# Two-layer graph network: edge groups of 128 instead of 256 as the unit of the window tables

## The diff under test

The tables are now by groups of 128 edges: 782 groups and 48 crossings make 830, and a step takes two of them, which may belong to different windows, so 416 steps. TensorE reads one packed word a step (the two column parities and whether any window begins) and has one branch; behind it a loop of two looks at each half. VectorE does the same with a table of ends. In `attend`, TensorE now waits for the clip of the step after before it opens a window, and no longer waits for a clip in other steps. The weights Wq, Wk and Wv are loaded at the end of `embed`, and Wq and Wk are balanced in `aggregate`, no more at the start of `dense`. The tables of `prepare` become longer: seven blocks of 128 groups in place of four of 256-edge groups.

```diff
-    GE = G * P
-    GROUPS = -(-E // GE)
+    GROUPS = -(-E // P)
     U = 8
-    ITERS = -(-(GROUPS + WINDOWS - 1) // U)
+    ITERS = -(-(GROUPS + WINDOWS - 1) // (G * U))
     STEPS = ITERS * U
-    TCH = -(-(STEPS + U) // P)
+    CHUNKS = STEPS * G
+    TCH = -(-(CHUNKS + U) // P)
...
+                        then(nc.vector.tensor_tensor(begin_t[:, :], new_t[:, 0:TS:2], new_t[:, 1:TS:2], ALU.max))
+                        then(nc.vector.scalar_tensor_tensor(begin_t[:, :], begin_t[:, :], 2.0, par[:, 1:TS:2], ALU.mult, ALU.add))
+                        then(nc.vector.scalar_tensor_tensor(begin_t[:, :], begin_t[:, :], 2.0, par[:, 0:TS:2], ALU.mult, ALU.add))
+                        then(nc.vector.tensor_scalar(begin_t[:, :], begin_t[:, :], float(D), None, ALU.mult))
+                        then(nc.vector.memset(end_t[:, 0:1], 0))
+                        then(nc.vector.tensor_tensor(end_t[:, 1:TS // G], new_t[:, 1:TS - 2:2], new_t[:, 2:TS:2], ALU.max))
...
# dense: the loads and the balancing leave it
-                        for k in range(2):
-                            sp.dma_start(w_st[k][:, :, :], given[k][:, :].rearrange("(c p) i -> p c i", p=P)).then_inc(w_in[k], 16)
                         load(0, 0)
                         load(1, 1)
-                        sp.wait_ge(w_split, KC)
-                        sp.dma_start(w_st[0][:, :, :], given[2][:, :].rearrange("(c p) i -> p c i", p=P)).then_inc(w_in[2], 16)
...
# embed
+                        for k, w in enumerate((Wq, Wk, Wv)):
+                            sp.dma_start(w_raw1[:, k, :, :], w[:, :].rearrange("(c p) i -> p c i", p=P)).then_inc(w1_in[k], 16)
...
# aggregate, VectorE
+                        def flush_ended(s):
+                            [ended] = load_values(mybir.EngineType.DVE, end_t, s, 1, 1)
+                            with dve.If(ended):
+                                with dve.Fori(0, G) as j:
+                                    m = s * G - 1 + j
+                                    [new] = load_values(mybir.EngineType.DVE, new_t, m, 1, 1)
+                                    with dve.If(new):
+                                        w = dve.value_load(win_t[0:1, ds(m - 1, 1)], min_val=0, max_val=WINDOWS - 1)
+                                        dve.wait_ge(ps_made, s + U)
+                                        alone(dve)
+                                        flush(w, w * WIDTH, (w & 1) * D)
...
+        def begun(engine, s):
+
+            [word] = load_values(engine, begin_t, s, 1, 7 * D)
+            return (word & D).with_bounds(min_val=0, max_val=D), ((word & (2 * D)) >> 1).with_bounds(min_val=0, max_val=D), word >> 11
...
# attend, TensorE
-                        def open_sums(s, i, u):
-                            [par] = load_values(mybir.EngineType.PE, par_t, s, 1, D)
-                            [new] = load_values(mybir.EngineType.PE, new_t, s, 1, 1)
-                            pe.wait_ge(clipped, s + 1)
-                            with pe.If(new):
-                                for a in range(2):
-                                    nc.tensor.matmul(acc[:, ds(par * 2 + a * D, ACC)], zero[0:1, 0:P], zero[0:1, 0:ACC],
-                                                     start=True, stop=False, skip_group_check=True)
-                            return par
+                        def open_sums(s, i, u, any_new):
+                            with pe.If(any_new):
+                                with pe.Fori(0, G) as j:
+                                    m = s * G + j
+                                    [new] = load_values(mybir.EngineType.PE, new_t, m, 1, 1)
+                                    with pe.If(new):
+                                        [w] = load_values(mybir.EngineType.PE, win_t, m, 1, WINDOWS - 1)
+                                        pe.wait_ge(clipped, s + 2)
+                                        for a in range(2):
+                                            nc.tensor.matmul(acc[:, ds((w & 1) * (2 * D) + a * D, ACC)], zero[0:1, 0:P], zero[0:1, 0:ACC],
+                                                             start=True, stop=False, skip_group_check=True)
...
                         def at(i, u):
-                            ended = steps(i, u, -1)
-                            if step := steps(i, u, 2):
-                                turn(*step)
+                            ended, turning = steps(i, u, -1), steps(i, u, 2)
                             if ended:
-                                par = open_sums(*ended)
-                                total(*ended, 0, par)
-                            if step := steps(i, u, 2):
-                                expand(*step)
+                                par0, par1, any_new = begun(mybir.EngineType.PE, ended[0])
+                            if turning:
+                                wins = load_values(mybir.EngineType.PE, win_t, turning[0] * G, G, WINDOWS - 1)
+                                turn(*turning)
                             if ended:
-                                total(*ended, 1, par)
+                                open_sums(*ended, any_new)
+                                total(*ended, 0, par0)
+                            if turning:
+                                expand(*turning, wins)
+                            if ended:
+                                total(*ended, 1, par1)
```

More of the change, by code:

```diff
@@ L46, in build @@
     EARLY, BATCH = 32, 4
-    assert WINDOWS * WIDTH < 1 << 15 and N <= OUTSIDE and WINDOWS == 2 * PAIRS + 1 == NB * FOURS + 1 and TS <= 512 and GROUPS <= 512 and D == 512 and ACC <= 512
+    assert WINDOWS * WIDTH < 1 << 15 and N <= OUTSIDE and WINDOWS == 2 * PAIRS + 1 == NB * FOURS + 1 and TS <= 1024 and GROUPS <= 1024 and D == 512 and ACC <= 512
     assert EARLY % BATCH == 0 and EARLY + NB <= WINDOWS <= 2 * EARLY
-    src_pad = nc.dram_tensor("src_pad", (GROUPS + 1, GE), I32).ap()
-    dst_pad = nc.dram_tensor("dst_pad", (GROUPS + 1, GE), I32).ap()
+    src_pad = nc.dram_tensor("src_pad", (GROUPS + 1, P), I32).ap()
+    dst_pad = nc.dram_tensor("dst_pad", (GROUPS + 1, P), I32).ap()
     y_d = nc.dram_tensor("y_d", (WINDOWS * P, 2 * D), F16).ap()
@@ L72, in build @@
         sums = sb(life, "sums", [P, WINDOWS * WIDTH])
[L73 to L76, removed]
+        src_t = sb(life, "src_t", [P, TS], I32)
+        rel_t = sb(life, "rel_t", [P, TS])
+        win_t = sb(life, "win_t", [1, TS], I16)
         new_t = sb(life, "new_t", [1, TS], I16)
+        begin_t = sb(life, "begin_t", [1, TS // G], I16)
+        end_t = sb(life, "end_t", [1, TS // G], I16)
         zero = sb(life, "zero", [1, D], F32R)
@@ L116, in prepare @@
                 win = sb(ctx, "win", [1, TS])
+                par = sb(ctx, "par", [1, TS], I16)
                 grp_col = sb(ctx, "grp_col", [P, TCH], I32)
                 win_col = sb(ctx, "win_col", [P, TCH])
[L119 to L123, removed]
+                eidx = sb(ctx, "eidx", [P, 2, TCH, P], I32)
+                rel = sb(ctx, "rel", [P, TCH, P])
+                idf = sb(ctx, "idf", [P, TCH, P])
+                ps_f = pb(ctx, "ps_f", [P, 1024])
+                ps_b = pb(ctx, "ps_b", [P, 1024])
                 ps_c = pb(ctx, "ps_c", [P, 512])
@@ L176, in _ @@
                         pe.wait_ge(first_f, 1)
-                        nc.tensor.matmul(ps_f[:, 0:GROUPS], ones[0:1, :], first[0:1, :], start=True, stop=True).then_inc(first_b, 1)
+                        for at in range(0, GROUPS, 512):
+                            n = min(512, GROUPS - at)
+                            last = nc.tensor.matmul(ps_f[:, at:at + n], ones[0:1, :], first[0:1, at:at + n], start=True, stop=True)
+                        last.then_inc(first_b, 1)
                         pe.wait_ge(counted, 1)
-                        nc.tensor.matmul(ps_b[:, 0:TS], ones[0:WINDOWS - 1, :], passed[0:WINDOWS - 1, :],
-                                         start=True, stop=True).then_inc(summed_b, 1)
+                        for at in range(0, TS, 512):
+                            n = min(512, TS - at)
+                            last = nc.tensor.matmul(ps_b[:, at:at + n], ones[0:WINDOWS - 1, :], passed[0:WINDOWS - 1, at:at + n],
+                                                    start=True, stop=True)
+                        last.then_inc(summed_b, 1)
                         pe.wait_ge(table_row, 1)
@@ L186, in _ @@
                         last.then_inc(cols_ps, 1)
-                        for n, (table, c) in enumerate((t, c) for t in range(2) for c in range(TCH)):
-                            if n < TCH:
-                                pe.wait_ge(masked, c + 1)
+                        for n, (table, c0) in enumerate((t, c) for t in range(2) for c in range(0, TCH, 4)):
+                            if table == 0:
+                                pe.wait_ge(masked, min(c0 + 4, TCH))
                             if n >= 2:
                                 pe.wait_ge(stored, n - 1)
```

(85 more changed lines are left out.)

80 lines of the change are left out of this document (39 added, 41 removed).

## The program it belongs to

```python
# x: (6250, 512) f32; src, dst: (100000,) int32, sorted by dst
h = relu(layernorm(x))
agg = segment_sum(h[src], dst); deg = segment_sum(1, dst)
z = relu((agg / max(deg, 1)) @ W_l.T + b_l + h @ W_r.T)
x = x + batchnorm(z) * gamma0 + beta0
h = relu(layernorm(x))
Q, K, V = h @ Wq, h @ Wk, h @ Wv                  # 8 heads of 64
score = exp(clip(sum(K[src] * Q[dst]) / 8, -5, 5))    # per edge and head
attn = segment_sum(V[src] * score, dst) / (segment_sum(score, dst) + 1e-6)
out = x + batchnorm(h + attn) * gamma1 + beta1
```

## Where the time went without the edit

| item | before |
|---|---|
| time, median of 3 runs | 3491.06 us |
| profiled execution: its time / its span | 3492.89 us / 3490.3 us |
| TensorE busy (matmul) | 2875.3 us, 82% |
| VectorE busy | 2360.0 us, 68% |
| ScalarE busy | 1584.9 us, 45% |
| GpSimd busy | 1887.9 us, 54% |
| `aggregate`, first transfer of rows issued | 247.1 us |
| `dense`, first product | 1424.3 us |
| `attend`, first transfer of rows issued | 1863.1 us |

### Its profile

How to read it: one execution, slowest core, us unless ns; L and a number is a source line. 1 busy time by engine, 2 the same in 40 slices (tenths; PEclk the granted TensorE clock), 3 DMA queues, 4 the chain that set the end, 5 groups by cost and what they waited for, 6 DMA issues and landing times. The chain is left out here.

```text
span 3490.3 us, 60197 instructions
## 1 busy us (share of the span) xinstructions
PE 2875.3 (82%) x12528; PEld 1726.0 (49%) x12529; DVE 2360.0 (68%) x4151; ACT 1584.9 (45%) x5772; POOL 1887.9 (54%) x1931
## 2 busy tenths in 40 slices
PE   4887766777767775799998999999999999999980
PEld 2442222222222222588885666666666666666630
DVE  4653333333333333655556999999999999999997
ACT  2540000000000000222225889899888898988950
POOL 1017777777777774111114555555555555555567
PEclk9997777777777776899998999999999999999995
DMA  2447777777777775344447999899998999998975
GB/s 88 147 136 207 207 207 208 208 208 206 207 208 208 207 207 156 114 147 145 150 149 266 315 317 318 314 319 315 315 318 314 318 316 316 315 316 315 317 248 198
DMA packets 263476, 828.04 MB, mean 237 GB/s; under 512 B 35237, under 2 KB 35239, under 8 KB 263402
## 3 DMA queue, kind: packets, MB, share of 16 engines
q0 software_dynamic: 197504, 693.22, 60.7%
q1 hardware_dynamic: 58910, 121.60, 10.1%
q10 hardware_dynamic: 7020, 12.80, 1.0%
HBM read 750.45 MB, written 77.83 MB: 237 GB/s over the span
## 5 line engine op out<-in xcount | busy, mean ns | idle before, releaser
L1065 POOL DMA_INDIRECT kv<-kv_d,src_t x880 | 845.9, 961 | 632.5 <-PE acc L1200 464.9
L1085 ACT ACTIVATE kv<-kv 128x64 f32<-128x64 f32 x4400 | 1145.9, 337 | 14.3
L816 POOL DMA_INDIRECT rows<-y_d,src_t x880 | 844.7, 960 | 485.7 <-issue 250.1
L1200 PE MATMUL acc<-kv,hot 128*128 128x260 f32 x3520 | 960.8, 395 | 77.4 <-issue 52.5
L903 PE MATMUL pss<-rows,hot 128*128 128x512 f16 x1760 | 569.0, 454 | 277.0 <-DMA rows<-y_d,src_t 252.7
L1200 PEld LDWEIGHTS acc<-kv,hot 128*128 128x128 f32 x3520 | 632.5, 190 | 291.9 <-issue 168.6
L1112 DVE TENSOR_TENSOR kv<-kv,ps_q 128x1024 f32<-128x1024 f32 x440 | 533.2, 1212 | 16.1 <-issue 9.2
L1123 DVE TENSOR_REDUCE score<-kv 128x16 f32<-128x1024 f32 x440 | 532.6, 1210 | 0.0
L1003 ACT ACTIVATE var<-var 128x512 f32<-128x512 f32 x2 | 1.3, 630 | 1136.1 <-DVE var L990 1136.1
L1181 PE MATMUL ps_q<-sums,hotT 128*128 x1760 | 455.1, 381 | 1.7 <-ACT hotT L1073 1.7
L837 DVE TENSOR_SCALAR rd<-psc 128x1 f32 (+1 forms) x49 | 7.7, 158 | 545.4 <-PE psc L905 545.4
(11 more groups left out here) (182 smaller groups left out, 2905.2 us busy)
## 6 DMA issues: line engine op xcount, KB each, us to landing
kv_d<-o_sb SPq DMA_DIRECT2D x49, 512.0 KB, 2.8
rows<-y_d,src_t POOLq DMA_INDIRECT x880, 3.7
kv<-kv_d,src_t POOLq DMA_INDIRECT x880, 5.4
y_d<-y SPq DMA_DIRECT2D x49, 256.0 KB, 2.0
x_d<-x_sb SPq DMA_DIRECT2D x49, 256.0 KB, 3.2
h_d<-h SPq DMA_DIRECT2D x49, 256.0 KB, 3.4
h1b<-h_d SPq DMA_DIRECT2D x49, 256.0 KB, 4.6
early_x<-x_d SPq DMA_DIRECT2D x49, 256.0 KB, 5.0
```

Of the source, the lines that this page charges most:

```text
L816: pool.indirect_dma_start(rows[:, u, g, :], None, y_d[0:N, :], bass.IndirectOffsetOnAxis(src_t[:, m:m + 1], 0)).then_inc(rows_in[u], 16)
L1065: pool.indirect_dma_start(kv[:, u, g, :], None, kv_d[0:N, :], bass.IndirectOffsetOnAxis(src_t[:, m:m + 1], 0)).then_inc(rows_in[u], 16)
L1085: last = nc.scalar.mul(v, v, weights(u)[:, b, h % HH:h % HH + 1])
L1200: last = nc.tensor.matmul(acc[:, ds(par * 2 + a * D, ACC)], hot[:, u, g, :], blocks(u)[:, 2 * g + a, HALF - HH:2 * HALF], start=False, sto ...
```

## Forecast, written ahead of the run

Both edge loops were taken as bound by per-step work, GpSimd's issue in the first and VectorE in the second: 3491 - 61 - 75 - 23 + 14 + 20 = 3366 us, with 3330 to 3410 us 8 times in 10.

## Timing with the edit

Slower: a run takes 12.5% more time than it did.

The kernel after takes 3927.19 us, the median of 4 runs (3924.09 to 3932.56), beside 3490.94 us for the kernel before (now the median of 4 runs): 1.1252 times as long, 95% interval 1.1234 to 1.1269. That is 436 us slower, where 125 us faster were forecast. The profiled execution has a span of 3924.4 us.

What follows compares the result with a forecast made beforehand.

Steps and rivals of the forecast that it cites:

- 24 steps of 3.14 us give 75 us: Second edge loop: VectorE is full, a step without a flush takes 3.14 us, and 24 fewer steps save 75 us.
- strongest way to the other side: Second loop: TensorE's reads ahead of transposes cost 0.35 us in 416 steps, 146 us back, about 3512 us; slower outcomes 0.05.
- I allow 0.4 us for each of 48 windows, 20 us: Second loop, windows' begins: waiting one clip later and two more branches on both engines add 20 us.
- TensorE and VectorE have slack there, so their inner loops at a window's begin and end cost nothing: First edge loop: GpSimd's issue of row transfers sets the pace, so the other engines' added loops cost 0 us.
- 14 forecast: Preparation: six more table transfers at 1.25 us each and longer tables add an estimated 14 us.
- 23 forecast: Start of dense stage: with weights ready, last coefficient to first product falls from 41.6 to about 19 us, 23 us gained.
- gain of 61 us in the first loop: First edge loop: 48 fewer row transfers, issued by GpSimd 1.264 us apart, save 61 us.

## Afterwards

### Why the prediction was wrong

The kernel became 436 us slower, 3490.94 to 3927.19 us, because the fewer steps were bought with register reads, branches and waits of the sequencers, and these came to lie on paths that wait for them. The forecast priced the engines' operations by their rows, and gave the sequencers' work almost nothing. Three causes were undone on the chip: the place of TensorE's reads in the second edge loop (171 us by itself), the longer code of VectorE's loop in the first (84 us by itself), and, on top of these two, TensorE's later wait and loop of two at a window's begin in the second (199 us). With all of them undone the kernel takes 3468.57 us; against the forecast of 3366 us, 459 of the 561 us are so accounted for.

1. **"24 steps of 3.14 us give 75 us" in the second loop failed, since the step itself got longer.** In each step TensorE reads a packed word (0.29 us) and two window numbers (0.53 us), and the change does so between the last total of one step and the transposes of the next. That place is on a closed chain: ScalarE copies the transposes, then scales the values, the last total waits for the scaled values, and the next transposes come behind that total. Away from the windows a step went from 3.20 to 3.80 us. With the transposes alone put back ahead of the reads the step was 3.25 us and the kernel 171 us faster (3756.46 us); with the reads alone moved ahead of the transposes in the kernel before, it took 3641.09 us, 150 us more. The forecast did name this as its strongest way to the other side, with 0.35 us a step, and gave all slower outcomes a chance of 0.05; the size was nearly right (171 us over 416 steps is 0.41 us, 150 us over 440 steps 0.34 us), and the chance was not. It should have read the trace's order of instructions: the kernel before had its reads behind the transposes, and the change moved them ahead.

2. **"I allow 0.4 us for each of 48 windows, 20 us" was the largest miss.** With the first cause here and the third below undone, undoing the later clip wait and the loop of two on TensorE together gave another 199 us, over 4 us for each of 48 windows. The allowance, for a wait one clip later and two more branches, left out what stands still meanwhile and what the clock does behind it. At 25 windows the later clip, which there lies behind VectorE's flush, ended TensorE's pause, and at 23 its loop with its reads and branches did; the pause was 2.3 to 2.4 us in the mean. In one of them TensorE had 0.62 us of work in 3 us, and then its granted clock fell from 1.00 to 0.50, from the 2.4 to the 1.2 GHz level, for 5.4 us on average (259 us in 48 stretches). Four matmuls of the totals took 1.92 us there instead of 1.14 us. This happened 48 times in the second loop of the kernel after and never in that of the kernel before. Undone alone the wait gave 68 us and the loop 105 us, and 42 and 23 half-clock stretches were left; undone together they gave 199 us, and 1 stretch was left. The Trainium skill, TensorE: Matmul & The Clock Gate, section "HAM oscillation — how this bites in real kernels", describes this pattern for waits on transfers: the clock falls in the wait and the next burst starts at the low clock, each time anew. The trace agrees, 48 stretches and 259 us, though here the waits are not for a transfer.

3. **"TensorE and VectorE have slack there, so their inner loops at a window's begin and end cost nothing" failed in the first loop, by the length of code and not by its work.** GpSimd's pace of 1.25 us a transfer held in the median, but it stood 140 us waiting for TensorE (17.7 us before), which waited for VectorE's one-hots. At the end of each pass of eight steps VectorE stood still for some 4.9 us, 4.2 us of it behind the branch back (0.3 us before), and in 47 passes a further 2.2 us behind the first branch over a flush; the instruction queue moved 285 packets instead of 33. Written as passes of four steps, with the same work, the loop fetched 34 packets and the kernel was 84 us faster (3843.13 us). The Trainium skill, Runtime: NRT & Kernel Launch, section "Instruction fetch mechanics", says that a taken branch to code that is not at hand must fetch it before the engine goes on; the trace agrees with its 285 packets. The Trainium skill says in that section, too, that kernels prefer full unrolling where possible. Here it was the longer unrolled body that was fetched anew in each pass, and the shorter one was not.

4. **What held.** Preparation took 14.6 us more (14 forecast), and the first product of the dense stage came 19.4 us behind the last coefficient instead of 41.6 us, 22 us gained (23 forecast). The gain of 61 us in the first loop was right as to GpSimd's pace, but VectorE's pauses became a second limit beside it.

What stays open is some 103 us between 3468.57 us and the 3366 us forecast. In the kernel with all three causes undone the first loop's transfers take 1083.5 us instead of the 1050 us that 831 intervals of 1.264 us would give, 33 us, and the 48 steps with a flush in the second loop 5.68 us instead of 3.97 us, 82 us, of which 20 us had been allowed for. For the second part the trace of that kernel has a pointer: VectorE stood idle 61.6 us ahead of its copies of the windows' sums, 31.6 us for nothing that the profile shows and 30.0 us for TensorE's totals, where it had stood 3.2 us in the kernel before. VectorE's own loop of two at a window's end fits the 31.6 us; it may have a share in the first loop as well, where GpSimd still waited 42.6 us for TensorE. No run took that loop away, so this is not shown.

### What to carry to other kernels

Where an engine is nearly full, place its register reads behind an instruction that others wait for, and follow the chain round before moving one: three reads of 0.29 us, moved ahead of the transposes, cost 150 us over 440 steps. Price a rare branch by what stands still meanwhile: 48 windows cost 199 us through a pause and the half clock behind it, not through their 0.5 us of matmuls. And look at the instruction queue's packets after any change to a loop: 33 to 285 packets meant 84 us, and a shorter body gave them back.

### What the runs showed of the hardware that was not expected

Reading one table value into a register takes 0.28 to 0.29 us on TensorE and on VectorE alike, and two values in one read 0.53 us. From the view of the helper's line, kernel after (min/median/max ns):

```profile
L942 PEldq TENSOR_LOAD <-begin_t x832: 282/290/478, 269.9 to 3766.5; - x167
L942 DVEq TENSOR_LOAD <-end_t x832: 280/286/529, 277.6 to 3766.8; - x167
L942 PEldq TENSOR_LOAD <-win_t x465: 283/526/549, 1913.9 to 3758.1; - x155
```

So one packed word saved one read of three, but the two window numbers brought it back: the sequencer's reads in an ordinary step of the second loop went from three times 0.29 us to 0.29 and 0.53 us, hardly less.

The granted clock fell behind pauses in which TensorE still did some work (0.62 us in 3 us in the kernel after, 1.04 us in 4 us in the one with the transposes put first again and VectorE's passes halved). In this second kernel, with TensorE's later wait at a window put back alone, it went on falling 42 times at 48 windows, with the loop of two alone written out 23 times, with both once. So a part of a pause is not worth its own length: the two gave 68 and 105 us singly, and 199 us together.
